# An attention and FFN block on one core: the opening rebuilt, with constant rows by transfer, the query split on GpSimd, and projections spread over the units

### What is the reference?

```python
q, k, v = (split(x @ W.T + b) for each of q, k, v)         # 16 heads of 8
q_stp, k3, v3 = q @ Wqs.T + bqs, k @ Wks.T + bks, v @ Wvs.T + bvs
cross_kv = jnp.cross(k3, v3, axis=-1)
scores = (einsum('bhqd,bhkd->bhqk', q, k) + einsum('bhqc,bhkc->bhqk', q_stp, cross_kv)) * temp
out = einsum('bhqk,bhkd->bhqd', softmax(scores), v) @ Wo.T + bo
x = layernorm(x + out)
x = layernorm(x + relu(x @ W1 + b1) @ W2 + b2)
```

### Which lines change?

- The constant rows of ones in `q_op` and `k_op` come by four transfers from a small tile, in place of whole-tile memsets on GpSimd and VectorE. GpSimd clears the kbias tiles.
- Batch 0's q and kbias are split on GpSimd, its k on VectorE with a scratch of its own; the projections of batch 0 are reordered by halves.
- Stores and loads are jobs of one operand each. Group 0's q is loaded as soon as it is stored, ahead of k.
- The opening has one projection to two maxima in place of one to each: seven before the maxima of unit 0 are split, in place of fourteen. bd and v of batch 2 follow that split, and batch 2's k and kbias go into the first units with batch 3's projections.
- Batch 1 is split in units 0 and 1 of batch 0 and stored group by group in units 2 and 3. Batches 2 and 3 are split in units 4 and 5, and stored in units 6 and 7, of the batch two before.
- The two runs of four warming matmuls around the first exponential are gone.

```diff
-def store_jobs(b):
-    return [("store", (b, 0)), ("store_kb", b), ("store", (b, 1)), ("store", (b, 2)), ("store", (b, 3))]
+def store_jobs(b, g):
+    return [("store", (b, 0, g)), ("store", (b, 1, g))]
...
 def load_jobs(G):
-    return [("load", G), ("load_kb", G)]
...
-LATE_PROJECT = [(0, 1), (0, 2), (0, 3), (0, 6), (1, 0), (1, 2), (1, 4), (1, 6), (2, 0), (2, 2), (2, 4)]
-LATE_SPLIT = {(0, 0): [("split", (1, 0))], (0, 3): [("split", (1, 1))], (0, 6): [("split", (1, 2))], (1, 0): store_jobs(1),
-              (1, 1): [("split", (2, 0))], (1, 4): [("split", (2, 1))], (1, 7): [("split", (2, 2))], (2, 1): store_jobs(2),
-              (2, 2): [("split", (3, 0))], (2, 6): [("split", (3, 1))], (3, 1): [("split", (3, 2))], (3, 2): store_jobs(3)}
+    return [("load", (G, 0)), ("load_kb", G), ("load", (G, 1))]
...
+LATE_PROJECT = ((0, 2), (0, 4), (0, 6), (1, 0), (1, 2), (1, 4), (1, 6), (2, 0), (2, 2), (2, 4), (2, 6), (3, 0), (3, 2), (3, 4))
+EARLY_SPLIT = {(0, 1): [("split", (1, 0))], (0, 5): [("split", (1, 1))], (1, 1): [("split", (1, 2))]}
+EARLY_STORE = {(2, 0): 0, (2, 2): 1, (2, 4): 2, (3, 0): 3}
+LATE_SPLIT = {(4, 2): 0, (4, 5): 1, (5, 4): 2}
+LATE_STORE = {(6, 0): 0, (6, 2): 1, (6, 4): 2, (7, 0): 3}
...
-                late += LATE_SPLIT.get((u, s), [])
+                    early.append((projections(2)[-3:] + projections(3))[LATE_PROJECT.index((u, s))])
+                late += EARLY_SPLIT.get((u, s), [])
+                if (u, s) in EARLY_STORE:
+                    late += [("store_kb", 1)] if (u, s) == (2, 0) else []
+                    late += store_jobs(1, EARLY_STORE[u, s])
             else:
...
+            if b + 2 < BATCH:
+                if (u, s) in LATE_SPLIT:
+                    late.append(("split", (b + 2, LATE_SPLIT[u, s])))
+                if (u, s) in LATE_STORE:
+                    late += [("store_kb", b + 2)] if (u, s) == (6, 0) else []
+                    late += store_jobs(b + 2, LATE_STORE[u, s])
...
 def opening_steps():
-    first = [("weights", 0), ("x_load", 0), ("x_load", 1), ("q", (0, 0)), ("q", (0, 1)), ("split_first", (0, 0)),
-             ("ac", (0, 0)), ("ac", (0, 1)), ("bd", (0, 0)), ("bd", (0, 1)), ("split_first", (0, 1)), ("k", (0, 0)),
-             ("k", (0, 1)), ("kbias", (0, 0)), ("split_first", (1, 0)), ("split_first", (1, 1)), ("split_first", (2, 0)),
+    first = [("weights", 0), ("x_load", 0), ("x_load", 1), ("q", (0, 0)), ("split_first", (0, 0)), ("ac", (0, 0)),
+             ("bd", (0, 0)), ("q", (0, 1)), ("split_first", (0, 1)), ("ac", (0, 1)), ("k", (0, 0)), ("bd", (0, 1)),
+             ("split_k", (1, 0)), ("kbias", (0, 0)), ("split_first", (2, 0)), ("k", (0, 1)), ("split_k", (1, 1)),
              ("v", (0, 0)), ("v", (0, 1))]
-    first += [("store", (0, 0)), ("store_kb", 0)] + load_jobs(0) + [("x_load", 2), ("store", (0, 1))] + load_jobs(1)
-    first += [("store", (0, 2))] + load_jobs(2) + [("store", (0, 3))] + load_jobs(3)
+    first += [("store", (0, 0, 0)), ("load", (0, 0)), ("store", (0, 1, 0)), ("store_kb", 0), ("load_kb", 0), ("load", (0, 1))]
+    first += [("x_load", 2)]
+    for g in range(1, GROUPS):
+        first += store_jobs(0, g) + load_jobs(g)
+    first += [("x_load", 3)]
     first += [("stage_v", g) for g in range(GROUPS)]
-    second = projections(1)
+    second, third = projections(1), projections(2)
     steps = [Step(jobs=first + second[:8])]
-    between = second[8:] + [("x_load", 3)] + projections(2)
+    between = second[8:] + third[:4] + [None, third[4]]
+    waiting = third[5:8]
     for step in range(OPENING_LEAD):
         tiles = max_tiles(2 * step, 2 * step + 2)
-        chain = [("max_split", 0), ("max_rows", 0)] if step == TILES else []
-        steps.append(Step(maxima=tiles[:1], jobs=between[:1]))
-        steps.append(Step(maxima=tiles[1:], jobs=chain[:1] + between[1:2] + chain[1:]))
-        between = between[2:]
-    steps[-1].jobs += between + [("warm", WARMING)]
+        jobs = [between[step]] if step < len(between) and between[step] else []
+        if step < TILES:
+            steps += [Step(maxima=tiles[:1]), Step(maxima=tiles[1:], jobs=jobs)]
+        elif step == TILES:
+            steps += [Step(maxima=tiles[:1], jobs=[("max_split", 0)]), Step(maxima=tiles[1:], jobs=jobs + waiting[:1] + [("max_rows", 0)])]
+        else:
+            steps += [Step(maxima=tiles[:1], jobs=waiting[1:2]), Step(maxima=tiles[1:], jobs=waiting[2:])]
...
-                        pe.wait_ge(group_loaded[g], plan.after(f"loaded{g}", ("load_kb", U // UNITS * GROUPS + g)))
...
+                    pe.wait_ge(S["row_read"], plan.after("row", ("bd", (b, 1))))
+                    if b == 0:
+                        pe.wait_ge(S["prepared"], PREPARED)
...
             for step in plan.steps:
+                if step.maxima[:1] == max_tiles(0, 1):
+                    pe.wait_ge(S["ones_set"], 64)
...
                                                    scalar=b_ac[0:CR, 1:2], in1=half_of(k3v[0:CR], half),
                                                    op0=ALU.add, op1=ALU.mult).then_inc(S["row_read"], 1)
-                elif kind == "split_first":
+                elif kind == "split_k":
                     which, half = i
-                    rows = KB_ROWS if which == 2 else P
                     cols = slice(HALF * half, HALF * (half + 1))
-                    v, part, r = val[0][which][:, cols], parts[which][:, :, cols], rest[0:rows, cols]
-                    dve.wait_ge(S["score_read"], plan.after("score", (("q", "k", "kbias")[which], (0, half))))
-                    wait(dve, S["parts_split"], plan.after("split", (kind, i)) - 1)
+                    v, part, r = val[0][which][:, cols], parts[which][:, :, cols], hid[:, half, :]
+                    dve.wait_ge(S["score_read"], plan.after("score", ("k", (0, half))))
                     then(nc.vector.tensor_copy(part[:, 0, :], v))
                     then(nc.vector.tensor_tensor(r, v, part[:, 0, :], ALU.subtract))
                     then(nc.vector.tensor_copy(part[:, 1, :], r))
-                    nc.vector.tensor_tensor(part[:, 2, :], r, part[:, 1, :],
-                                            ALU.subtract).then_inc(S["parts_split"], 1)
+                    nc.vector.tensor_tensor(part[:, 2, :], r, part[:, 1, :], ALU.subtract).then_inc(S["k_split"], 1)
...
-            nc.vector.memset(k_op[:].rearrange("p a t -> p (a t)").bitcast(F32), TWO_ONES).then_inc(S["cleared"], 1)
-            for i in range(VAL_BUFS):
-                nc.vector.memset(val[i][2][:], 0.0).then_inc(S["prepared"], 1)
             dve.wait_ge(S["w_rest"], 16)
...
             def job(kind, i):
-                if kind == "split":
+                if kind == "split_first":
+                    which, half = i
+                    cols = slice(HALF * half, HALF * (half + 1))
+                    rows = KB_ROWS if which == 2 else P
+                    v, part, r = val[0][which][:, cols], parts[which][:, :, cols], rest[0:rows, cols]
+                    pool.wait_ge(S["score_read"], plan.after("score", ("kbias" if which else "q", (0, half))))
+                    alone(pool)
+                    wait(pool, S["parts_split"], plan.after("split", (kind, i)) - 1)
+                    alone(pool)
+                    then(nc.gpsimd.tensor_copy(part[:, 0, :], v))
+                    then(nc.gpsimd.tensor_tensor(r, v, part[:, 0, :], ALU.subtract))
+                    then(nc.gpsimd.tensor_copy(part[:, 1, :], r))
+                    nc.gpsimd.tensor_tensor(part[:, 2, :], r, part[:, 1, :],
+                                            ALU.subtract).then_inc(S["parts_split"], 1)
+                elif kind == "split":
...
-            nc.gpsimd.memset(q_op[:].rearrange("p a t -> p (a t)").bitcast(F32), TWO_ONES).then_inc(S["cleared"], 1)
+            nc.gpsimd.memset(ones[:], 1.0).then_inc(S["ones_ready"], 1)
+            for i in range(VAL_BUFS):
+                nc.gpsimd.memset(val[i][2][:], 0.0).then_inc(S["kb_zeroed"], 1)
             nc.gpsimd.memset(v_cur[:].rearrange("p c h w -> p (c h w)"), 0.0).then_inc(S["v_zeroed"], 1)
             pool.wait_ge(S["v_zeroed"], 1)
-            nc.gpsimd.memset(v_cur[:].rearrange("p c h w -> p (c h) w")[:, :, HD:HD + 1], 1.0).then_inc(S["cleared"], 1)
+            nc.gpsimd.memset(v_cur[:].rearrange("p c h w -> p (c h) w")[:, :, HD:HD + 1], 1.0).then_inc(S["v_zeroed"], 1)
+            pool.wait_ge(S["v_zeroed"], 2)
...
-            pool.wait_ge(S["cleared"], 3)
...
-                    b, g = i
+                    b, op, g = i
                     rows = slice(GH * HD * g, GH * HD * (g + 1))
-                    for op in range(2):
-                        split = ("split_first", (op, 1)) if b == 0 else ("split", (b, op))
+                    if b == 0 and op == 1:
+                        sp.wait_ge(S["k_split"], plan.after("split_k", ("split_k", (1, 1))))
+                    else:
```

(83 more changed lines are left out.)

### Where does the old version spend its time?

The page is one execution under the profiler, slowest core; times in us unless marked ns, Lnnn a source line. Parts: engine busy times, 40 slices in busy tenths (PEclk is TensorE's granted clock), DMA queues, the critical chain, the costliest instruction groups (busy, mean ns, idle before and its releaser), DMA issues.

```text
span 856.3 us, 13199 instructions
## 1 busy us (share of the span) xinstructions
PE 772.7 (90%) x4912; PEld 231.0 (27%) x4914; DVE 701.9 (82%) x878; ACT 606.6 (71%) x1173; POOL 146.4 (17%) x163
## 2 busy tenths in 40 slices
PE   8797989979999999999999999999999999999876
PEld 4231222212222322322232223232222223222323
DVE  7486987969889998899889988999889988998202
ACT  3122767857877788778877787778877887778761
POOL 3052042700202020202002100202020200220021
PEclk9796989989999999999999999999999999999999
DMA  3860256240122200001222000002222000000000
GB/s 132 198 138 1 55 120 134 59 109 18 28 36 64 41 3 2 1 27 41 40 40 64 2 2 2 27 2 40 40 52 52 2 2 2 28 2 2 2 26 12
DMA packets 26111, 35.26 MB, mean 41 GB/s; under 512 B 5376, under 2 KB 14336, under 8 KB 26048
## 3 DMA queue, kind: packets, MB, share of 16 engines
q1 hardware_dynamic: 26048, 34.42, 18.2%
HBM read 18.94 MB, written 15.47 MB: 40 GB/s over the span
## 4 chain that ended last, share of the span: by engine, by line
PE 66%; DVE 11%; ACT 11%; issue 6%; SPq 2%; DMA 1%; POOL 1%; ACTq 0%; POOLq 0%; DVEq 0%
PE pv_bank L421 26%; PE score_bank L390 22%; ACT probs L618 10%; DVE neg_max L754 6%; PE row_bank L406 5%; PE score_bank L515 3%; PE row_bank L523 3%; PE row_bank L486 2%; SPq L877 1%; PE score_bank L441 1%; DVE stats L645 1%; PE score_bank L454 1%; PE score_bank L455 1%; DVE pre_ln L718 1%; DVE mean_var L653 1%
## 5 line engine op out<-in xcount | busy, mean ns | idle before, releaser
L754 DVE TENSOR_REDUCE neg_max<-row_bank 128x1 f32<-128x1024 f32 x512 | 610.9, 1219 | 79.5 <-PE row_bank L406 69.4
L618 ACT ACTIVATE probs<-score_bank 128x512 f32<-128x512 f32 x1024 | 541.1, 599 | 163.6 <-PE score_bank L390 163.6
L390 PE MATMUL score_bank<-q_op,k_op 54*128 54x512 bf16 x1024 | 320.8, 386 | 46.7 <-ACT probs L618 33.7
L406 PE MATMUL row_bank<-k_op,q_op 51*128 51x512 bf16 x1024 | 328.5, 390 | 14.7 <-DVE neg_max L754 9.2
L421 PE MATMUL pv_bank<-probs,v_cur 128*32 128x512 f32 x2048 | 275.3, 610 | 0.7 <-ACT probs L618 0.7
L390 PEld LDWEIGHTS score_bank<-q_op,k_op 54*128 54x128 bf16 x1024 | 73.1, 94 | 373.1 <-ACT probs L618 315.7
L406 PEld LDWEIGHTS row_bank<-k_op,q_op 51*128 51x128 bf16 x1024 | 69.5, 94 | 67.7 <-DVE neg_max L754 48.3
L774 POOL TENSOR_SCALAR rstd<-mean_var 128x4 f32<-128x4 f32 x16 | 3.7, 233 | 411.8 <-DVE mean_var L653 212.9
L421 PEld LDWEIGHTS pv_bank<-probs,v_cur 128*32 128x32 f32 x2048 | 40.4, 108 | 77.0 <-issue 60.4
L515 PE MATMUL score_bank<-x1T,wt 128*128 128x512 f32 x64 | 35.2, 639 | 0.0
L726 DVE TENSOR_TENSOR pre_ln<-row_bank,x_b 128x256 f32<-128x256 f32 x16 | 6.8, 424 | 34.1 <-PE row_bank L523 34.1
(11 more groups left out here) (96 smaller groups left out, 384.5 us busy)
## 6 DMA issues: line engine op xcount, KB each, us to landing
q_op<-stacked_q SPq DMA_DIRECT2D x32, 192.0 KB
k_op<-stacked_k SPq DMA_DIRECT2D x32, 192.0 KB
stacked_q<-q_parts SPq DMA_DIRECT2D x16, 192.0 KB, 2.8
stacked_k<-k_parts SPq DMA_DIRECT2D x16, 192.0 KB, 3.0
xT<-x_t SPq DMA_DIRECT2D x4, 512.0 KB, 5.5
stacked_q<-q_parts SPq DMA_DIRECT2D x16, 128.0 KB, 2.7
stacked_k<-k_parts SPq DMA_DIRECT2D x16, 128.0 KB, 3.0
resid_in<-x SPq DMA_DIRECT2D x8, 256.0 KB, 2.8
```

What stands on the lines that cost most here:

```text
L390: nc.tensor.matmul(bank[:], k_op[rows, 2 * g + pair, c * P:(c + 1) * P], q_op[rows, 2 * g + pair, qh * HALF:(qh + 1) * HALF], start=True, ...
L406: mm = nc.tensor.matmul(half_of(bank, kh), q_op[r:r + KB, 2 * g + pair, q0:q0 + P], half_of(k_op[r:r + KB, 2 * g + pair], kh), start=True, ...
L618: nc.scalar.activation(probs[:, c % 2, hh, :], bank[:], ACT.Exp).then_inc(S["score_read"], 1)
L754: nc.vector.tensor_reduce(neg_max[:, U % 2, hh, t:t + 1], bank[:], AX_X, ALU.max, negate=True).then_inc(S["row_read"], 1)
```

### What were the times without the change?

| | |
|---|---|
| time before, median of 3 | 857.55 us (856.93 to 859.81) |
| profiled execution, its own time | 858.35 us |
| its span in the profile | 856.3 us |
| busy: PE / DVE / ACT / POOL | 772.7 / 701.9 / 606.6 / 146.4 us |
| VectorE's maxima: 512 of them | 610.9 us, mean 1219 ns |
| chain that ended last | PE 66%, DVE 11%, ACT 11%, issue 6% |
| mean granted clock of TensorE | 0.975 of full speed |

### What happened to the run time?

The edit saved 1.5% of the run time.

| | before | after |
|---|---|---|
| time, median | 857.26 us (856.93 to 859.81, 4 runs) | 844.86 us (842.95 to 846.16, 4 runs) |
| ratio after to before, 95% interval | | 0.9847 [0.9819, 0.9875] |
| span of the profiled execution | 856.3 us | 844.3 us |
| busy: PE / DVE / ACT / POOL | 772.7 / 701.9 / 606.6 / 146.4 us | 766.2 / 698.4 / 606.7 / 157.2 us |
| mean granted clock | 0.975 | 0.977 |

The kernel is 12.4 us faster. The first view of the kernel after is its chain of waits, 0 to 85 us (start us, us, what), which answers to the earlier trace rows. L421 is the maximum's matmul, L469 half a k projection, L461 bd, L490 v, L405 the scores.

The account below looks back on a forecast made before the run. Bound by a chain: group 0's split, store and load, then one in-order stream of maxima and projections, then unit 0's shift. Terms -9 -1.5 -7 +5 -2 = -14.5 us gave 843 us, range 833 to 853.

Parts of the forecast that it names:

- the projections spread over the units: Seven opening projections instead of fourteen: 9 us gained before the maxima's split; batch 2's k and kbias in batch 0 cost 5.
- the earlier load: Opening: group 0's load lands 1.5 us earlier, since q is stored and loaded before k is ready.
- the warming matmuls: Around the first exponential: removing the eight matmuls returns about 2 us.
- the moved splits and stores: Batch 0: stores spread over the steps no longer hold back a shift TensorE waits 5.6 us for; 7 us gained.
- the opening's 9 us: Opening, load of group 0 to the maxima's split: some 27 us instead of 36, about 9 us gained.

### Why the time fell, and what of the prediction was right

The prediction was 843 us (833 to 853); 844.86 was measured, so its size and direction were right. That the sum came out so close is in part luck: the projections spread over the units, counted at 9 us gained and 5 paid, brought 1 us or nothing, the earlier load and the warming matmuls less than the 3.5 us counted, and the moved splits and stores more than their 7.

**The main cause: batch 3's stores no longer stand ahead of unit 4's shift.** A unit's scores need its shift, the split and transposed row maxima, which go out and back through SyncE's queue. In the kernel before, split and store of batches 1, 2 and 3 formed a serial chain through one buffer of parts and that same queue. From unit 1's shift to unit 4's it took 81.4 us. Unit 4's shift was ready at 171.93 us and was stored at 179.57, behind the last of batch 3's stores; TensorE waited 5.6 us for it and went on at a granted clock of 0.66, a mixture of its two levels (1.2 and 2.4 GHz). With nothing but batch 3's split and stores moved out of units 2 and 3, the kernel before took 850.47 us instead of 857.55, and the wait was gone; with batch 2's moved too, 850.33. The new kernel with the old order of projections took 846.00 us (0.9858 of the time before); with the old plan of splits and stores as well, 856.54 (0.9973). So moving batches 2 and 3 is worth 7.2 us by itself and the whole new plan, which moves batch 1's stores too, some 10 us beside the rebuilt front, of 13 by the same ratios (12.4 by the medians). The prediction gave this stall 7 us; the term was right by itself.

**What the prediction did not see: the chain also swallows gains.** It added its terms. But as long as the chain of splits and stores ends last at unit 4, what TensorE gains while it runs, from unit 1's shift on, only lengthens the wait at its end. With the new kernel's front (ones by transfer, GpSimd's split of q, loads by operand) and without the warming matmuls, but with the old plan, unit 3's shift was stored 2.5 us earlier than before, unit 4's only 0.8, and the wait for it grew from 5.6 to 7.5 us. In the kernel before without the warming matmuls unit 3's came 1.4 us earlier, unit 4's 0.2 later, and the wait grew to 7.0. This does not explain why the plan is worth 10 us in one pair of kernels and 7.2 in the other: between unit 1's and unit 4's shift both save about the same (12.4 and 11.9 us). By the profiles the rest lies ahead of unit 1's shift and behind unit 4's; its cause is open.

**The term that failed: the opening's 9 us.** The prediction counted the maxima up to their split and took the gain there for the gain of the kernel. The count was right: the split starts at 55.55 us in the new kernel and at 65.26 and 67.48 in two kernels with the new front and the old order of projections, 9.7 to 11.9 us later. Two things then took the gain away. First, from the start of the split to the first scores it was 5.4 us before (67.88 to 73.25) and is 12.3 us now. With the projections put back into the opening of the new kernel it was 7.2 us, although the split of the maxima beside GpSimd's split of batch 1 was no faster there (3.2 us, against 2.7 in the new kernel and 1.6 before). So some 5 us of it are the second half of bd and the two v, which now stand on TensorE between the split and the scores: the transposition waits behind bd, and the scores wait behind v. They take 2 us each, since TensorE's clock is at 0.50 from 55 to 70 us, after a stretch in which it was busy for 3.74 of 5 us. Second, the projections taken out of the opening run in units 0 to 3, on an engine that is full there. With all fourteen put back, the first scores came 4.6 us later, yet unit 4's shift 1.3 us earlier, so the move costs 5.9 us in the units. The prediction had 5 us for this. Nine gained and five paid left it 4 us; measured are 846.00 us without the spread and 844.86 with it, with intervals that overlap.

**What the low clock costs the first scores is open.** With matmuls of zeros that held the clock at 1.00 up to 60 us, the path from the split to the first scores was as long as without them (12.4 us): VectorE did not free the row bank for bd any sooner, and bd's second half and the two v ran after the clock had fallen, at 2 us each again. No run had them at full clock in this place. Elsewhere at a clock of 1.00 half a bd took 1.11 us (the first half, in that same run) and half a v 1.17 (in the opening with the projections put back), so by an estimate from these rows the low clock adds some 2.6 us to the three.

**The smaller terms.** The load of group 0 was to land 1.5 us earlier. It landed at 32.67 us against 32.02, and over all the profiles at 31.4 to 33.0 us in the four kernels with the new front and at 32.0 to 34.0 in the four with the old: a gain of 1.5 us is not shown. Group 0's q is stored and loaded early, but k's load, which now comes last, is issued at 28.70 us behind kbias, whose stores take 2.65 us to land. The eight warming matmuls were to return 2 us; taking them out of the kernel before seems to shorten unit 0 by about 1 us (from one profile each), and the time hardly at all (858.12 against 858.69 us). From unit 4's shift to that of unit 0 of batch 2, where the moved splits and stores now run, the new kernel takes 1.9 us longer, which the prediction did not have.

**What else stays open.** Up to unit 1's shift, the kernel with the old order of projections and the new plan is 2.2 us ahead of the one with the old plan (94.69 against 96.88). Both split batch 1 at about the same time. The first had a clock of 0.99 from 80 to 90 us, the second 0.72; why the clock came back earlier no run shows.

### What carries over to other kernels?

Before adding up gains along a timeline, look for a chain on other engines that ends later on, here a transfer queue and a buffer with one copy: gains made while it runs only become a longer wait at its end. When work is taken out of a stretch that waits and put into one where its engine is full, count it as paid again. And count a stage up to the instruction that the next stage needs (here the first scores), with everything that stands in the queue ahead of it.

### What did the runs show of the hardware?

VectorE's copy between two small tiles of SBUF stops while GpSimd runs an elementwise instruction. In the kernel before, the instructions of VectorE and of GpSimd around 119 us are, from their timelines:

```profile
119.40 2.03 DVE L701 CAST max_parts<-max_rest 128x16 bf16<-128x16 f32 x1
```

```profile
119.27 2.13 POOL L800 TENSOR_TENSOR rest<-q_val,q_parts 128x1024 f32<-128x1024 f32 x1
```

From 70 to 200 us this cast runs five times in the kernel before, with a median of 174 ns. Here it begins 0.13 us after GpSimd's instruction, takes 2.03 us and ends with it. In the kernel after, the same happens to both casts of unit 0's split:

```profile
55.46 1.56 DVE L722 CAST max_parts<-neg_max 128x16 bf16<-128x16 f32 x1
...
57.26 0.93 DVE L724 CAST max_parts<-max_rest 128x16 bf16<-128x16 f32 x1
```

```profile
54.87 2.12 POOL L835 TENSOR_TENSOR rest<-q_val,q_parts 128x1024 f32<-128x1024 f32 x1
57.12 1.04 POOL L836 CAST q_parts<-rest 128x1024 bf16<-128x1024 f32 x1
```

They end at 57.02 and 58.19 us, GpSimd's at 56.99 and 58.16. The maxima, read from PSUM, keep their 1.22 us beside GpSimd. The Trainium skill (SBUF — State Buffer, section "Who interferes with whom") states that the two engines share a port pair as an exclusive lock, that a cast can take it in a two-port mode, and that the second to issue blocks fully until the first is done. The rows above agree: 174 ns become 2.03, 1.56 and 0.93 us, each up to the end of GpSimd's instruction.

Work on a free engine is thus not free for a short link on the other: the split of unit 0's maxima, four operations, takes 2.7 us (55.55 to 58.29) in the kernel after, and 1.6 us in the kernel before, where one of the four was held up.

A second point is the price of issuing transfers. One batch's stores are 26 transfers; in the kernel before, batch 1's occupy SyncE's queue from 100.19 to 115.77 us, 0.6 us each, without a wait between them. Unit 4's maxima were transposed at 170.8 us; their store, a transfer of 0.63 us in the queue, stands behind batch 3's and begins at 179.57.
